# Reordering the seam between the attention loop and the FFN loop, and running the last FFN pair in halves

## The chip, the cores and the metric

The kernel runs on one core of a Trainium2 chip. Its time is that of one execution on the device, in microseconds (us); the median of three runs is given. One further execution was recorded by the hardware profiler: all rows of the trace come from it. The engines are PE (TensorE), DVE (VectorE), ACT (ScalarE), POOL (GpSimd) and SP (SyncE, which here only issues DMAs).

## The reference, cut to what matters

```python
x = x + xattn(layernorm(x), token_ids, ctx, ctx, ctx)   # 2048 tokens of 512; 4 experts by token id
x = x + ffn(layernorm(x), w1, b1, ln_g, ln_b, w2, b2)
# xattn, expert e: silu(h @ ctx[e].T) * (h @ ctx[e].T) @ ctx[e]
# ffn:
h = gelu(silu(bitlinear(x, w1, b1)))                     # 512 -> 2048
h = layer_norm(h, ln_g, ln_b)                            # over 2048
return bitlinear(h, w2, b2)                              # 2048 -> 512
# bitlinear: rms_norm and 8-bit quantisation of each row, ternary weights, then a matmul
```

## The kernel before, in words

The 2048 tokens are sorted by expert and lie in 16 tiles of 128 rows. The kernel has two stages.

The first is a loop of 21 steps over 19 units (a tile with one expert; a tile that holds two experts gives two units). In a step PE makes the first product of unit i and the second product of unit i-1 (L1084). DVE adds the result to x (L888), takes LayerNorm statistics, centres the row into `q_row` (L902), takes its largest value and the factor `qmul` (L937). POOL quantises the row (L433), PE transposes it (L1099), and DVE copies it out of PSUM as `q1T` (L873). In the last steps PE begins the FFN: `first_half(t, h)` makes half of z of tile t (four banks of PSUM hold one z), eight matmuls (L1118) and two bias matmuls (L1123).

Between the loops stands the seam. The bias rows of the tiles 8 to 15 need 1/scale of their rows: DVE computes it (`inverses`, `inverse_rests`, L855 to L864), PE transposes it (`inverse_rows`, L1105) and DVE copies it out (`evacuate_inverses`, L869). Before, all three stand between the last `evacuate_q` and the first `centre`. SP loads two broadcast rows: `g_bc` once the first products are done, and `b_bc` (L355), with the last transposed piece of W2 behind it (L337), once the second products of all units are done (semaphore `mm2`). `centre(1)` writes where that last piece was read from, and so waits for it. POOL's last bias load, `residual(3)` (L412), stands in POOL's order after the quantisation of tile 15.

The second stage is a loop over 8 pairs of tiles A and B, one order written out by hand for each engine:

- ACT: SiLU of z (L547, two halves a tile), GELU (L599, with a table load), the squares for the variance (`variance`, L605) and for the mean square (`mean_square`, L612).
- POOL: rstd of LayerNorm (`norm3`, L452 and L454), rstd of the rms (`norm4`, L458 and L460), quantisation (`quantise2`, L464), the indirect DMA that stores the tile (`store`, L468).
- DVE: `centre` (L960, L965), `scale_shift` (L972), `largest` (L976), the small factors (L981 to L988), `evacuate_q2` (L955), `output` (L996).
- PE: 16 transposes (`transpose_q2`, L1186), 16 matmuls (`second_product`, L1193), and z of later tiles between them.

In a DVE round `output` of the pair before stands between the two `scale_shift` and after the last factor. `o_sb` has one buffer for each tile of a pair, so `output(t)` waits until the store of tile t-2 has landed. After the last round nothing is left for PE but the transposes and the second products of the tiles 14 and 15.

Of the kernel before, what the change touches and what calls it, by code (L numbers as in the profile page):

```python
# [18 lines left out]
F16 = mybir.dt.float16  # L19
# [28 lines left out]
def build(nc, x, itok, ctx, w1, b1, ln_g, ln_b, w2, b2, out):  # L48
# [7 lines left out]
    with stack:  # L56
# [3 lines left out]
        def sem(name):  # L60
            return stack.enter_context(nc.semaphore(name))
# [175 lines left out]
        ps_t2 = bank(4, 2).bitcast(F16)  # L237
        ps_o = [bank(6), bank(7)]

        tok_in, b1_in = sem("tok_in"), sem("b1_in")  # L240
        ctx_in = [sem(f"ctx_in{e}") for e in range(E)]
        w_in = [sem("w1_in"), sem("w2_in")]
# [24 lines left out]
        cen_ok, nrm_ok, ssr_ok, ve4_ok, rms_ok = (sem(n) for n in ("cen_ok", "nrm_ok", "ssr_ok", "ve4_ok", "rms_ok"))  # L267
        am2_ok, amr2_ok, amrec2_ok, a2_ok, qmul2_ok = (sem(n) for n in ("am2_ok", "amr2_ok", "amrec2_ok", "a2_ok", "qmul2_ok"))
        q2_ok, tr2, q2T_ok, mmo, o_ok = (sem(n) for n in ("q2_ok", "tr2", "q2T_ok", "mmo", "o_ok"))

        CONSTS = 12
        HEAD = 8
# [31 lines left out]
        def slot_x(j):  # L304
            return x_slots[:, j * D:(j + 1) * D]
# [6 lines left out]
        def apart(eng, *waits):  # L312
            for w, v in waits:
                after(eng, w, v)
            eng.nop(nofuse=True)

        block = stack.enter_context(nc.Block())

# [42 lines left out]
        def _(pool):  # L361
# [88 lines left out]
            def norm3(t, p):  # L450
                apart(pool, (ssq_ok, t + 1))
                nc.gpsimd.tensor_scalar(ve3[:, p:p + 1], ssq[:, p:p + 1], 1.0 / F, EPS, ALU.mult, ALU.add).then_inc(ve3_ok, 1)  # L452
                pool.wait_ge(ve3_ok, t + 1)
                nc.gpsimd.tensor_tensor(rstd3[:, p:p + 1], ve3[:, p:p + 1], neghalf[:, 0:1], ALU.pow).then_inc(rstd3_ok, 1)  # L454
# [7 lines left out]
            def quantise2(t, p):  # L462
                apart(pool, (qmul2_ok, t + 1), (tr2, t - 1))
                nc.gpsimd.tensor_scalar(q2[p], nrm[p], qmul2[:, p:p + 1], MAGIC + HALF_BITS, ALU.mult, ALU.add).then_inc(q2_ok, 1)  # L464

            def store(t, p):
                pool.wait_ge(o_ok, t + 1)
                nc.gpsimd.indirect_dma_start(  # L468
                    out=out_rows, out_offset=bass.IndirectOffsetOnAxis(ap=gidx[:, t:t + 1], axis=0),
                    in_=o_sb[p], in_offset=None, bounds_check=TOKENS - 1, oob_is_err=False,  # L470
                ).then_inc(stored[p], 16)

            residual(T // 4 - 1)
            for n in range(PAIRS):
                A, B = 2 * n, 2 * n + 1
                norm3(A, 0)
                norm3(B, 1)
                if n:
                    store(A - 2, 0)
                norm4(A, 0)  # L480
                norm4(B, 1)
                quantise2(A, 0)
                quantise2(B, 1)
                if n:
                    store(B - 2, 1)
# [4 lines left out]
        def _(act):  # L490
# [117 lines left out]
            def mean_square(t, p):  # L608
                act.wait_ge(nrm_ok, t + 1)
                after(act, ssr_ok, t)  # L610
                act.wait_ge(ssq_ok, t - p + 2)
                nc.scalar.activation(squares, nrm[p], ACT.Square, accum_out=ssr[:, p:p + 1]).then_inc(ssr_ok, 1)  # L612
# [14 lines left out]
                    variance(2 * n + p, p)  # L627
            for p in range(2):
                mean_square(T - 2 + p, p)

        @block.vector
        def _(dve):
# [238 lines left out]
            def evacuate_q(j):  # L871
                dve.wait_ge(trq, j + 1)
                nc.vector.tensor_scalar(q1T[:, j * D:(j + 1) * D], ps_q, -HALF_BIAS, None, ALU.add).then_inc(q1T_ok, 1)  # L873

            def step(i):
# [21 lines left out]
                if slot(j):  # L897
                    apart(dve, (rq_ok, j - 1), (xc_ok, j - 1), (ln2_st, j + 1))
                    nc.vector.bn_aggr(mv2[:, jp, :], st2[:, :]).then_inc(ln2_mv, 1)
                    dve.wait_ge(ln2_mv, j + 1)  # L900
                    after(dve, trq, j - 1)
                    nc.vector.tensor_tensor(q_row[:, jp, :], slot_x(j), mv2[:, jp, 0:1].broadcast_to([P, D]),  # L902
                                            ALU.subtract).then_inc(xc_ok, 1)
                if i == FIRST_INV + 2:
                    evacuate_inverses(0)
                if i == ROUND0:
# [39 lines left out]
                if slot(j - 1):  # L946
                    evacuate_q(j - 1)

            for i in range(STEPS):
                step(i)  # L950

            def evacuate_q2(t, p):
                dve.wait_ge(tr2, t + 1)
                after(dve, mmo, t - 1)
# [36 lines left out]
            def output(t, p):  # L991
                dve.wait_ge(mmo, t + 1)
                dve.wait_ge(res_ok[t // 4], 16)
                dve.wait_ge(a2_ok, t + 1)
                after(dve, stored[p], 8 * (t - p))
                nc.vector.scalar_tensor_tensor(o_sb[p], ps_o[p], a2[:, t % 4:t % 4 + 1], slot_x(t), ALU.mult, ALU.add).then_inc(o_ok, 1)  # L996

            evacuate_q(T - 1)
            inverses(1)
            inverse_rests(1)  # L1000
            evacuate_inverses(1)
            dve.wait_ge(ln_g_in, 16)
            for n in range(PAIRS):
                A, B = 2 * n, 2 * n + 1
                centre(A, 0)
                centre(B, 1)
                if n:
                    evacuate_q2(B - 2, 1)
                scale_shift(A, 0)
                if n:  # L1010
                    output(A - 2, 0)
                scale_shift(B, 1)
                largest(A, 0)
                row_scale(A, 0)
                quant_scale(A, 0)
                largest(B, 1)
                row_scale(B, 1)
                quant_scale(B, 1)
                if n:
                    output(B - 2, 1)  # L1020
                evacuate_q2(A, 0)
            evacuate_q2(T - 1, 1)
            output(T - 2, 0)
            output(T - 1, 1)

# [1 line left out]
        def _(pe):  # L1027
# [103 lines left out]
            def step(i):  # L1131
                p = i % 2
                if unit(i):
                    off, at = expert_at(i), slot_at(i)

                    def h_of(n):
                        return hT[:, bass.ds(at + n * P, P)]

                    if i < 4:
                        pe.wait_ge(ct_hi, 2 * i + 2)  # L1140
                        pe.wait_ge(ct_lo, 2 * i + 2)
                    if slot(i):
                        pe.wait_ge(hT_ok, i + 1)
                    after(pe, g_ok, i - 1)
                    product(ps_s[p], h_of, off, (0, 1))
                if unit(i - 1):
                    pe.wait_ge(glo_ok, i)
                    after(pe, gT_ok, i - 1)
                    halves_T(ps_g, g_half, trg)
                if unit(i):  # L1150
                    product(ps_s[p], h_of, off, (2,)).then_inc(mm1, 1)
                if slot(i + 1):
                    transpose_h(i + 1)
                if i < 2:
                    ctx_T(i + 2, 0)
                    ctx_T(i + 2, 1)
                if slot(i - 6):
                    transpose_q(i - 6)
                if unit(i - 1):
                    goff = expert_at(i - 1)  # L1160
                    if i == 1:
                        pe.wait_ge(ct_hi, 2 * E - 1)
                    if i == 2:
                        pe.wait_ge(ct_lo, 2 * E - 1)
                    pe.wait_ge(gT_ok, i)
                    after(pe, x1_ok, i - 2)
                    product(ps_y[1 - p], lambda n: gT[:, n * P:(n + 1) * P], goff, range(3)).then_inc(mm2, 1)
                if i == FIRST_INV + 1:
                    inverse_rows(0)
                if i == MEAN:  # L1170
                    pe.wait_ge(asum_ok, 1)
                    nc.tensor.matmul(ps_ws, ones_f[:, :], asum2[:, :], start=True, stop=True).then_inc(wsum, 1)

                if i == UNITS - 1:
                    first_half(0, 0)
                if i == UNITS:
                    first_half(0, 1)

            for i in range(STEPS):
                step(i)  # L1180
# [12 lines left out]
                    last = nc.tensor.matmul(ps_o[p], q2T[p][:, k * P:(k + 1) * P], w2T[:, k, :], start=(k == 0), stop=(k == KF - 1))  # L1193
                last.then_inc(mmo, 1)

            first_half(1, 0)
            transpose_q(T - 1)
            first_half(1, 1)
            first_product(2)
            inverse_rows(1)  # L1200
            pe.wait_ge(inv_rows_ok, 4)
            first_product(3)
            for part in range(2):
                pe.wait_ge(wT_in[1][part], 16 * PIECES // 2)
            for n in range(PAIRS):
                A, B = 2 * n, 2 * n + 1
                if n < PAIRS - 2:
                    first_half(A + 4, 0)
                transpose_q2(A, 0)
                if n < PAIRS - 2:  # L1210
                    first_half(A + 4, 1)
                transpose_q2(B, 1)
                second_product(A, 0)
                if n < PAIRS - 2:
                    first_product(B + 4)
                second_product(B, 1)


# [24 lines left out]
```

## Time and profile before

| | |
|---|---|
| median of 3 runs | 365.94 us (365.35 to 366.01) |
| the profiled execution | 365.66 us, of which the span from the first to the last instruction is 363.9 us |
| mean granted TensorE clock over the span | 0.957 of full speed |
| busy, share of the span | PE 79%, DVE 82%, ACT 76%, POOL 59% |

The span is what the trace shows; 1.8 us of the execution lie around it. A share over the whole span mixes the two loops, the seam and the end, which have different limits, so the stretches are read one by one.

### The profile page before, as it was taken

How to read it: one execution, taken by the hardware profiler on the slowest of the kernel's cores; microseconds unless marked ns; L12 is line 12 of the kernel's file. 1: busy time of each engine (PE TensorE's matmuls, PEld its weight loads, DVE VectorE, ACT ScalarE, POOL GpSimd, SP SyncE). 2: the span in 40 equal slices, each digit the busy share in tenths (PEclk: the TensorE clock that was granted, in tenths of full speed). 3: DMA queues.
4: the chain of work that ended last, by engine and by line, in shares of the span. 5: the costliest groups of instructions: out<-in, count | busy, mean ns of one | idle time of the engine just before them, and what ended most of it. 6: DMA issues, size and time to landing. Idle time of an engine off the chain costs nothing.

```text
span 363.9 us, 6163 instructions
## 1 busy us (share of the span) xinstructions
PE 286.1 (79%) x1802; PEld 144.7 (40%) x1802; DVE 299.9 (82%) x509; ACT 275.9 (76%) x302; POOL 215.7 (59%) x262
## 2 busy tenths in 40 slices
PE   0336779889989989979881899989797979768283
PEld 0224445445546544434330244435353534334141
DVE  5759874589998898999838899999999999999931
ACT  3855865999886668646679899999999999995300
POOL 3462375456776888666516556657575657486722
PEclk9999899999999999999995889999999999999669
DMA  6916979200051089349990000000000100000001
GB/s 221 329 38 198 380 268 357 63 3 0 2 101 17 3 143 145 64 82 182 217 216 2 3 0 29 31 29 31 29 31 2 51 9 29 31 29 29 30 31 58
DMA packets 27151, 31.92 MB, mean 88 GB/s; under 512 B 18144, under 2 KB 18160, under 8 KB 26352
## 3 DMA queue, kind: packets, MB, share of 16 engines
q1 hardware_dynamic: 22448, 18.94, 18.6%
q0 software_dynamic: 4672, 12.59, 13.9%
q8 instruction: 17, 0.28, 0.3%
q14 instruction: 14, 0.11, 0.1%
HBM read 23.09 MB, written 4.19 MB: 75 GB/s over the span
## 4 chain that ended last, share of the span: by engine, by line
PE 39%; DVE 27%; issue 15%; POOL 9%; ACT 6%; DVEq 1%; POOLq 0%; ACTq 0%
PE ps L1084 14%; PE ps L1118 9%; PE ps L1193 8%; DVE stage L972 5%; DVE pair_s L976 4%; PE ps L1186 3%; PE ps L1048 2%; POOL stage L464 2%; DVE q_row L902 2%; POOL stage L445 2%; POOL h_buf L437 2%; PE ps L1123 1%; DVE stage L955 1%; ACT ct L519 1%; DVE x_slots L888 1%
## 5 line engine op out<-in xcount | busy, mean ns | idle before, releaser
L1118 PE MATMUL ps<-halves,q1T 128*128 128x512 f16 x256 | 64.0, 395 | 19.2 <-issue 10.3
L1084 PE MATMUL ps<-ct,hT 128*128 x228 | 56.7, 386 | 5.9 <-issue 3.6
L1193 PE MATMUL ps<-halves,stage 128*128 128x512 f16 x256 | 59.8, 389 | 1.2 <-DVE stage L955 1.2
L1084 PE MATMUL ps<-ct,gT 128*128 x228 | 52.4, 380 | 3.9 <-ACT gT L562 2.8
L468 POOL DMA_INDIRECT out_dram<-ct,gidx x16 | 27.9, 1744 | 35.9 <-DVE ct L996 34.8
L1118 PEld LDWEIGHTS ps<-halves,q1T 128*128 128x128 f16 x256 | 24.1, 101 | 50.9 <-issue 28.1
L547 ACT ACTIVATE stage<-ps,a 128x1024 f32<-128x1024 f32 x32 | 34.6, 1104 | 7.3 <-PE ps L1123 7.2
L972 DVE SCALAR_TENSOR_TENSOR stage<-stage,pair_s,ct 128x2048 f32<-128x2048 f32 x16 | 37.5, 2343 | 1.2 <-POOL pair_s L454 1.2
L965 DVE SCALAR_TENSOR_TENSOR stage<-stage,pair_s,hT 128x2048 f32<-128x2048 f32 x16 | 37.6, 2353 | 0.6
L1193 PEld LDWEIGHTS ps<-halves,stage 128*128 128x128 f16 x256 | 24.7, 100 | 31.2 <-issue 4.1
L976 DVE TENSOR_REDUCE pair_s<-stage 128x1 f32<-128x2048 f32 x16 | 36.4, 2277 | 0.0
L464 POOL TENSOR_SCALAR stage<-stage,pair_s 128x2048 f32<-128x2048 f32 x16 | 31.6, 1978 | 7.9 <-DVE pair_s L988 7.2
L612 ACT ACTIVATE ct<-stage 128x2048 bf16<-128x2048 f32 x16 | 30.6, 1910 | 5.9 <-DVE stage L972 5.9
L605 ACT ACTIVATE ct<-stage,pair_s 128x2048 bf16<-128x2048 f32 x16 | 32.0, 2000 | 2.8 <-DVE pair_s L960 2.5
L1084 PEld LDWEIGHTS ps<-ct,hT 128*128 x228 | 21.7, 99 | 29.1 <-issue 11.0
L1084 PEld LDWEIGHTS ps<-ct,gT 128*128 128x128 f16 x228 | 22.0, 97 | 27.3 <-issue 6.1
L562 ACT ACTIVATE gT<-ps 128x1024 f16<-128x1024 f16 x19 | 19.3, 1016 | 16.3 <-PE ps L1048 16.2
L599 ACT ACTIVATE stage<-stage 128x2048 f32<-128x2048 f32 x16 | 30.5, 1908 | 0.1
L1186 PE MATMUL ps<-ident,stage 128*128 128x128 f16 x256 | 18.8, 232 | 13.0 <-POOL stage L464 11.6
L433 POOL TENSOR_SCALAR q_row<-q_row,qmul 128x512 f32<-128x512 f32 x16 | 15.7, 982 | 17.2 <-DVE qmul L937 17.2
L955 DVE TENSOR_SCALAR stage<-ps 128x2048 f16<-128x2048 f16 x16 | 19.5, 1221 | 6.2 <-PE ps L1186 6.2
L387 POOL DMA_INDIRECT x_slots<-in_x_dram,gidx x16 | 16.0, 1001 | 13.6 <-DVE gidx L694 9.0
(174 smaller groups left out, 572.8 us busy)
## 6 DMA issues: line engine op xcount, KB each, us to landing
stage<-in_L_ffn_w_dram SPq DMA_DIRECT2D x2, 4096.0 KB, 15.2
stage<-in_ctx_dram SPq DMA_DIRECT2D x4, 1024.0 KB, 8.9
x_slots<-in_L_ffn_b_dram POOLq DMA_DIRECT2D x4, 1024.0 KB, 9.9
hT<-in_L_ffn_ln_g_dram SPq DMA_DIRECT2D x1, 1024.0 KB, 7.6
ct<-in_L_ffn_ln_b_dram SPq DMA_DIRECT2D x1, 1024.0 KB, 7.7
x_slots<-in_x_dram,gidx POOLq DMA_INDIRECT x16, 3.7
out_dram<-ct,gidx POOLq DMA_INDIRECT x16, 4.1
halves<-stage SPq DMA_TRANSPOSE x14, 3.3
```

The source lines that it names most:

```text
L464: nc.gpsimd.tensor_scalar(q2[p], nrm[p], qmul2[:, p:p + 1], MAGIC + HALF_BITS, ALU.mult, ALU.add).then_inc(q2_ok, 1)
L547: nc.scalar.activation(hid[p][:, part], ps_z[:, part], ACT.Silu, scale=a1[:, t:t + 1]).then_inc(act_ok, 1)
L599: nc.scalar.activation(hid[p], hid[p], ACT.Gelu, accum_out=hsum[:, p:p + 1]).then_inc(gelu_ok, 1)
L605: nc.scalar.activation(squares, hid[p], ACT.Square, bias=negmu[:, p:p + 1], accum_out=ssq[:, p:p + 1]).then_inc(ssq_ok, 1)
L612: nc.scalar.activation(squares, nrm[p], ACT.Square, accum_out=ssr[:, p:p + 1]).then_inc(ssr_ok, 1)
L965: nc.vector.scalar_tensor_tensor(nrm[p], hid[p], negmu[:, p:p + 1], g_bc, ALU.add, ALU.mult).then_inc(cen_ok, 1)
L972: nc.vector.scalar_tensor_tensor(nrm[p], nrm[p], rstd3[:, p:p + 1], b_bc, ALU.mult, ALU.add).then_inc(nrm_ok, 1)
L976: nc.vector.tensor_reduce(am2[:, p:p + 1], nrm[p], AX.X, ALU.max, apply_absolute_value=True).then_inc(am2_ok, 1)
L1084: last = nc.tensor.matmul(dst, lhsT(a * KD + k), ct[:, bass.ds(off + (b * KD + k) * D, D)], start=(n == 0 and k == 0), stop=(n == 2 and k ...
L1118: nc.tensor.matmul(bank(n), q1T[:, t * D + k * P:t * D + (k + 1) * P], w1T[:, n * 4:(n + 1) * 4, k, :], start=(k == 0), stop=False)
L1186: last = nc.tensor.transpose(ps_t2[:, k * P:(k + 1) * P], q2_half[p][:, k * P:(k + 1) * P], ident[:, :])
L1193: last = nc.tensor.matmul(ps_o[p], q2T[p][:, k * P:(k + 1) * P], w2T[:, k, :], start=(k == 0), stop=(k == KF - 1))
```

## The change

It has four parts.

1. PE: the second half of z of tile 0 and both halves of z of tile 1 stand before the second product of the last unit, and no longer after it.
2. DVE: `centre(0)` moves into the last step, between the centring of tile 15's row and its largest value; `centre(1)` stands before the last `evacuate_q`. `inverses` and `inverse_rests` of the tiles 8 to 15 move to the end of the first pair's round, before `evacuate_q2(0)`; `evacuate_inverses` moves to the second round, between the two `centre`. PE's `inverse_rows(1)` moves behind `transpose_q2(0)`.
3. The last pair: DVE makes both `scale_shift` and all factors before `output(12)` and `output(13)`; POOL makes `norm4` before the two stores and puts them behind the quantisation.
4. The last pair again: each tile is quantised, transposed and multiplied in two halves of 1024 columns, in banks that z no longer needs; ACT copies tile 14's transposes out of PSUM, DVE those of tile 15.

The core of the diff:

```diff
 # PE, in step(i), ahead of the second product of unit i-1
+if i == UNITS:
+    pe.wait_ge(gT_ok, UNITS)
+    first_half(0, 1)
+    first_product(1)
...
-if i == UNITS:
-    first_half(0, 1)
 # PE, after the loop
-first_half(1, 0)
+first_product(2)
 transpose_q(T - 1)
-first_half(1, 1)
-first_product(2)
-inverse_rows(1)
-pe.wait_ge(inv_rows_ok, 4)
 first_product(3)
 # PE, last pair
+transpose_part(0, 0)
+transpose_part(0, 1)
+second_part(0, 0)
+transpose_part(1, 0)
+transpose_part(1, 1)
+second_part(0, 1)
+second_part(1, 0)
+second_part(1, 1)
 # DVE, in step(i), behind the centring of row j
+if i == UNITS + 1:
+    dve.wait_ge(ln_g_in, 16)
+    centre(0, 0)
 # DVE, after the loop
+centre(1, 1)
 evacuate_q(T - 1)
-inverses(1)
-inverse_rests(1)
-evacuate_inverses(1)
-dve.wait_ge(ln_g_in, 16)
 for n in range(PAIRS):
-    centre(A, 0)
-    centre(B, 1)
     if n:
+        centre(A, 0)
+        if n == 1:
+            evacuate_inverses(1)
+        centre(B, 1)
         evacuate_q2(B - 2, 1)
+    if n == PAIRS - 1:
+        scale_shift(A, 0)
+        scale_shift(B, 1)
+        for p in range(2):
+            largest(A + p, p)
+            row_scale(A + p, p)
+            quant_scale(A + p, p)
+        break
...
+    else:
+        inverses(1)
+        inverse_rests(1)
     evacuate_q2(A, 0)
-evacuate_q2(T - 1, 1)
+output(T - 4, 0)
+output(T - 3, 1)
+for h in range(2):
+    dve.wait_ge(tr2_part, h + 3)
+    nc.vector.tensor_scalar(q2T[1][:, part_of(h)], ps_t2_end[1][:, part_of(h)], -HALF_BIAS, None, ALU.add).then_inc(q2T_15, 1)
 # ACT, at the end
+act.wait_ge(mmo, T - 2)
+for h in range(2):
+    act.wait_ge(tr2_part, h + 1)
+    nc.scalar.activation(q2T[0][:, part_of(h)], ps_t2_end[0][:, part_of(h)], ACT.Copy, bias=-HALF_BIAS).then_inc(q2T_14, 1)
 # POOL, last pair
+if n == PAIRS - 1:
+    norm4(A, 0)
+    norm4(B, 1)
+    quantise2_parts(A, 0)
+    quantise2_parts(B, 1)
+    store(A - 2, 0)
+    store(B - 2, 1)
+    break
```

## Rows read from the trace of the kernel before

**Rows 1.** Busy time by stretch: length, five engines, granted clock, DMA share, GB/s.

```profile
250.09:269.00 18.91, 16.98 (x103) 7.78 (x102) 18.24 (x21) 18.22 (x19) 12.03 (x13) 1.00 0.08 29
...
337.00:348.70 11.70, 3.59 (x33) 3.29 (x33) 9.15 (x13) 2.68 (x4) 8.88 (x8) 0.59 0.08 32
```

**Rows 2.** The chain that ended last, 335 us to the end: start, length, what.

```profile
335.64 0.66 DVE ct L996
...
341.74 1.98 POOL stage L464
...
343.77 1.90 PE ps L1186 x16
...
345.70 1.23 DVE stage L955
...
347.07 1.86 PE ps L1186 x16
348.93 8.93 PE ps L1193 x32
...
357.89 0.76 DVE ct L996
```

**Rows 3.** Timeline at the last unit and the seam: start, length, engine, line, operation.

```profile
172.84 1.02 ACT L562 ACTIVATE gT<-ps 128x1024 f16<-128x1024 f16 x1 [0.90 <-PE ps L1048]
...
174.00 2.76 PE L1084 MATMUL ps<-ct,gT 128*128 x12 [0.97 <-ACT gT L562]
...
177.23 0.75 DVE L888 SCALAR_TENSOR_TENSOR x_slots<-ps,slot_c,x_slots 128x512 f32 x1 [0.50 <-PE ps L1084]
...
178.97 1.89 PE L1118 MATMUL ps<-halves,q1T 128*128 128x512 f16 x8
...
181.09 0.21 DVE L937 TENSOR_SCALAR qmul<-amrec,rq 128x1 f32<-128x1 f32 x1
...
182.14 1.31 POOL L412 DMA_DIRECT2D x_slots<-in_L_ffn_b_dram  x1
...
183.03 0.42 DVE L855 TENSOR_SCALAR a<-amr,wmean 128x8 f32<-128x8 f32 x1
...
184.56 0.18 DVE L864 CAST a1s<-a1r 128x8 bf16<-128x8 f32 x1
...
185.93 1.28 ACT L599 ACT_TABLE_LOAD   x1
...
187.22 1.91 ACT L599 ACTIVATE stage<-stage 128x2048 f32<-128x2048 f32 x1
...
189.58 1.39 DVE L869 COPY silu<-ps 6x1024 bf16<-6x1024 bf16 x2 [4.83 <-PE ps L1105]
```

**Rows 4.** The two loads held back until the second products are done: landing times.

```profile
ct<-in_L_ffn_ln_b_dram SPq DMA_DIRECT2D x1, 1024.0 KB, 7.7
...
DMA to landing us min/median/max: 6.8/8.0/9.2
```

**Rows 5.** Timeline of the first pair: DVE beside POOL, and the wait at its end.

```profile
196.44 2.35 DVE L972 SCALAR_TENSOR_TENSOR stage<-stage,pair_s,ct 128x2048 f32<-128x2048 f32 x1 [0.46 <-POOL pair_s L454]
196.49 2.35 POOL L452 TENSOR_SCALAR pair_s<-pair_s 128x1 f32<-128x1 f32 x1
...
209.83 1.22 DVE L955 TENSOR_SCALAR stage<-ps 128x2048 f16<-128x2048 f16 x1 [2.04 <-PE ps L1186]
```

**Rows 6.** Timeline: PE's first work after a long idle; the last quantisation and store.

```profile
198.41 3.57 PE L1118 MATMUL ps<-halves,q1T 128*128 128x512 f16 x8 [8.87 <-ACT stage L547]
...
344.70 1.97 POOL L464 TENSOR_SCALAR stage<-stage,pair_s 128x2048 f32<-128x2048 f32 x1 [0.98 <-DVE pair_s L988]
...
359.43 0.97 POOL L468 DMA_INDIRECT out_dram<-ct,gidx  x1 [2.48 <-DVE ct L996]
```

**Rows 7.** Stretches of 0.5 us in which the clock rose; columns as in Rows 1.

```profile
202.50:203.00 0.50, 0.50 (x5) 0.19 (x4) 0.50 (x1) 0.36 (x1) 0.04 (x1) 0.82 0.00 0
...
352.50:353.00 0.50, 0.50 (x3) 0.21 (x2) 0.00 (x0) 0.00 (x0) 0.00 (x0) 0.63 0.00 0
```

More of the change, by code:

```diff
@@ L238, in build @@
         ps_o = [bank(6), bank(7)]
+        ps_o_end = [bank(2), bank(3)]
+        ps_t2_end = [bank(4, 2).bitcast(F16), bank(0, 2).bitcast(F16)]
         tok_in, b1_in = sem("tok_in"), sem("b1_in")
@@ L269, in build @@
         q2_ok, tr2, q2T_ok, mmo, o_ok = (sem(n) for n in ("q2_ok", "tr2", "q2T_ok", "mmo", "o_ok"))
+        q2_part, tr2_part, q2T_14, q2T_15 = (sem(n) for n in ("q2_part", "tr2_part", "q2T_14", "q2T_15"))
         CONSTS = 12
@@ L315, in apart, with part_of @@
             eng.nop(nofuse=True)
+        def part_of(h):
+            return slice(h * F // 2, (h + 1) * F // 2)
         block = stack.enter_context(nc.Block())
@@ L464, in quantise2, with quantise2_parts @@
                 nc.gpsimd.tensor_scalar(q2[p], nrm[p], qmul2[:, p:p + 1], MAGIC + HALF_BITS, ALU.mult, ALU.add).then_inc(q2_ok, 1)
+            def quantise2_parts(t, p):
+                apart(pool, (qmul2_ok, t + 1), (tr2, t - 1))
+                for h in range(2):
+                    nc.gpsimd.tensor_scalar(q2[p][:, part_of(h)], nrm[p][:, part_of(h)], qmul2[:, p:p + 1], MAGIC + HALF_BITS,
+                                            ALU.mult, ALU.add).then_inc(q2_part, 1)
             def store(t, p):
@@ L947, in step @@
                     evacuate_q(j - 1)
-            for i in range(STEPS):
-                step(i)
             def evacuate_q2(t, p):
@@ L995, in output @@
                 after(dve, stored[p], 8 * (t - p))
-                nc.vector.scalar_tensor_tensor(o_sb[p], ps_o[p], a2[:, t % 4:t % 4 + 1], slot_x(t), ALU.mult, ALU.add).then_inc(o_ok, 1)
+                nc.vector.scalar_tensor_tensor(o_sb[p], (ps_o_end if t >= T - 2 else ps_o)[p], a2[:, t % 4:t % 4 + 1], slot_x(t), ALU.mult, ALU.add).then_inc(o_ok, 1)
+            for i in range(STEPS):
+                step(i)
+            centre(1, 1)
             evacuate_q(T - 1)
-            inverses(1)
-            inverse_rests(1)
-            evacuate_inverses(1)
-            dve.wait_ge(ln_g_in, 16)
             for n in range(PAIRS):
                 A, B = 2 * n, 2 * n + 1
-                centre(A, 0)
-                centre(B, 1)
                 if n:
+                    centre(A, 0)
+                    if n == 1:
+                        evacuate_inverses(1)
+                    centre(B, 1)
                     evacuate_q2(B - 2, 1)
+                if n == PAIRS - 1:
[6 more added lines that the diff above has]
+                    break
                 scale_shift(A, 0)
@@ L1020, in _ @@
                     output(B - 2, 1)
+                else:
+                    inverses(1)
+                    inverse_rests(1)
                 evacuate_q2(A, 0)
-            evacuate_q2(T - 1, 1)
+            output(T - 4, 0)
+            output(T - 3, 1)
+            for h in range(2):
+                dve.wait_ge(tr2_part, h + 3)
+                nc.vector.tensor_scalar(q2T[1][:, part_of(h)], ps_t2_end[1][:, part_of(h)], -HALF_BIAS, None, ALU.add).then_inc(q2T_15, 1)
             output(T - 2, 0)
@@ L1204, in _, with transpose_part, second_part @@
                 pe.wait_ge(wT_in[1][part], 16 * PIECES // 2)
+            def transpose_part(p, h):
+                pe.wait_ge(q2_part, 2 * p + h + 1)
+                for k in range(h * KF // 2, (h + 1) * KF // 2):
+                    last = nc.tensor.transpose(ps_t2_end[p][:, k * P:(k + 1) * P], q2_half[p][:, k * P:(k + 1) * P], ident[:, :])
+                last.then_inc(tr2_part, 1)
+            def second_part(p, h):
+                pe.wait_ge(q2T_15 if p else q2T_14, h + 1)
+                for k in range(h * KF // 2, (h + 1) * KF // 2):
+                    last = nc.tensor.matmul(ps_o_end[p], q2T[p][:, k * P:(k + 1) * P], w2T[:, k, :], start=(k == 0), stop=(k == KF - 1))
+                if h:
+                    last.then_inc(mmo, 1)
             for n in range(PAIRS):
                 A, B = 2 * n, 2 * n + 1
+                if n == PAIRS - 1:
+                    pe.wait_ge(q2T_ok, T - 2)
+                    pe.wait_ge(act_ok, 2 * T)
+                    transpose_part(0, 0)
[6 more added lines that the diff above has]
+                    second_part(1, 1)
+                    break
                 if n < PAIRS - 2:
@@ L1209, in _ @@
                 transpose_q2(A, 0)
+                if n == 0:
+                    inverse_rows(1)
                 if n < PAIRS - 2:
@@ L1215, in _ @@
                     first_product(B + 4)
+                if n == 0:
+                    pe.wait_ge(inv_rows_ok, 4)
                 second_product(B, 1)
```

## Prediction

> **What bounds the kernel now.** I read the busy time by stretch first, since the shares of the page mix stages. In a round of the pair loop DVE works 18.24 of 18.91 us and the granted clock is full; at the end, from 337.0 to 348.7, PE works 3.59 of 11.7 us at 0.59 of the clock [rows 1]. So the loop of pairs is DVE's, and what is off DVE's list there buys nothing unless it shortens DVE's list; the end belongs to a chain that passes from engine to engine. That chain I read next: quantise (1.98 us on POOL), transpose (1.90), evacuate (1.23), transpose again (1.86), 32 matmuls (8.93), output, store [rows 2]. Each of these steps waits for the whole of the one before. The third view is the timeline of the seam, where one looks for what DVE waits for between the last unit (177.23) and the first centre (191.0, where the copy of the inverse rows ends): the copy alone waited 4.83 us for PE [rows 3]. Last come the landing times of the two loads that the second products hold back [rows 4].
>
> **The end (parts 3 and 4).** Times are on the clock of the trace.
>
> - `output(12)` no longer stands ahead of the second `scale_shift`: what follows on DVE comes 0.66 us earlier [rows 2]. The quantisation, at 341.74 before, starts at 341.1. POOL's `norm4(15)` ahead of it hangs on the same shift and moves with it.
> - The first half of the quantisation takes half of 1.98 and some 0.05 for a second issue: it ends at 342.1. Eight transposes, half of 1.90, end at 343.1. ACT's copy of 128x1024 from PSUM has a row of its own shape, 1.02 us [rows 3]: 344.2. The first matmul runs at 344.3, where it stood at 348.93 [rows 2].
> - The second half of tile 14 (quantised to 343.1, transposed to 344.1, copied to 345.2) and tile 15 (quantised from 344.70 - 0.66 = 344.0 to 346.1 [rows 6]) come while PE is in the first eight matmuls, so PE has no gap from 344.3 on. It still owes 32 matmuls and 16 transposes. At 1.2 GHz a matmul takes 0.43 us (8 in 3.57 less the last's fall-off [rows 6]) and eight take 3.42; at 2.4 GHz the row of eight gives 1.89 with its tail, 1.76 net [rows 3]. Eight transposes take 0.95 slow, and some 0.5 fast as half of that. The sum is 4 x 3.42 + 2 x 0.95 = 15.6 us all slow, 4 x 1.76 + 2 x 0.5 = 8.0 all fast.
> - When does the clock rise? Before, PE took up work for good at 347.07 and the clock rose at about 352.8, 5.7 later; after the idle stretch ahead of 198.41 it rose at about 202.6, 4.2 later [rows 2, 6, 7]. Now PE begins at 342.1 and is unbroken from 344.3: between 342.1 + 4.2 = 346.3 and 344.3 + 5.7 = 350.0. I take the middle, 348. Then 3.7 of 15.6 is done slow, and the rest takes 0.763 x 8.0 = 6.1: the matmuls end at 354.1, where they ended at 357.86. Gain 3.7. With the early rise it is 4.5, with the late one 2.7; if the clock rises no earlier than before, at 352.85, 8.55 of 15.6 is done by then and the end is 356.5: gain 1.4.
> - The covers. DVE's copy of tile 15's first half (half of 1.23) hides behind eight matmuls of tile 14; if that cover went, 0.6 is added. The stores of 12 and 13, issued before at 337 and 347, go behind the quantisation: about 346.2 and 347.3, at 0.97 each [rows 6]. `output(14)` and `output(15)` wait until these have landed; with the last store's issue and landing taking under 4.5 together (359.43 to the end of the span at 363.9), that is by 351 and 352, ahead of 354.1. If it came later, each us would count in full. From the last matmul on nothing changes: 357.86 to 363.9 was 6.0 and stays.
>
> **The seam (parts 1 and 2).** PE's three halves of z take the place of the second product. A half takes 1.89 and its bias matmuls 0.3, 2.2 in all [rows 3]: from 174.0, 6.6 us, so the second product runs from 180.6 to 183.3, and x of the last unit comes at 183.7 instead of 177.23. Queued behind that on DVE stand tile 15's statistics, centring, largest value and `qmul`; for `qmul` wait POOL's quantisation and behind it `residual(3)` and `norm3`. What comes earlier is ACT: z of tile 1 is whole at 180.6, the last SiLU half (taken as long as the copy of that shape, 1.02) ends near 181.7, the table load takes 1.28 and GELU 1.91, so GELU(0) starts near 183.1 (before 187.22) and is done at 185.1.
>
> - From x to the end of `qmul` DVE took 4.1 us (177.23 to 181.30 [rows 3]). `centre(0)` now stands in the middle of that, at about 186, behind GELU(0)'s end, so GELU is no wait; a centre takes 2.35 (the same shape as in [rows 5]) and 0.2 for its small factor. `qmul` ends at 183.7 + 4.1 + 2.5 = 190.3, `evacuate_q(14)` by 190.8, and `centre(1)` could run from 190.9.
> - It writes where the last piece of W2 is read from. That piece and `b_bc` were sent off as the second products ended, at 176.8; now at 183.3. The landings took 7.7 and 9.2 [rows 4], so `b_bc` is there at 191.0 and the piece at about 192.9. `centre(1)` waits some 2 us and runs from 192.9 to 195.3: a wait that the trace of before does not have. Its bounds are 190.9 (the queue is emptier now) and 194.
> - `evacuate_q(15)` ends at 195.7, and `scale_shift(0)` runs from 195.9 where it stood at 196.44 [rows 5]. The upper bound is POOL: `residual(3)` (1.31 [rows 3]) and the two small instructions of `norm3(0)`, for which I put 0.8, if they can only begin as `centre(1)` ends, give 197.4. The lower is 193.7, if neither the piece nor POOL holds it.
> - Why POOL can be held: its tiny L452 took 2.35 us beside DVE's 2.35 us L972, from the same moment [rows 5]. The Trainium skill, "SBUF — State Buffer", section "Who interferes with whom", says why: a VectorE instruction with two SBUF inputs and a GpSimd one that reads SBUF exclude each other for a whole instruction, and the row agrees. By that rule the moved centres, which have two SBUF inputs, speak against this change, since they now lie beside POOL's work on tile 15; by a reading in which they overlapped freely the seam would come out near the lower bound.
> - `inverses` and the rests run for 1.7 us (183.03 to 184.74) and go to the end of the first round, where DVE waited 2.04 [rows 3, 5]. That wait would have shrunk with ACT being 2 us ahead, so the two share it; I take the first `evacuate_q2` at 209.0 for 209.83, a gain of 0.8. If the cover were gone altogether, 1.7 is added.
> - `evacuate_inverses`, 1.39 [rows 3], goes into the second round, where DVE is full: it costs 1.39 there. Before it stood on the path too, but inside the time DVE would have waited for GELU anyway.
> - PE's `inverse_rows(1)` costs 0.6 in the first round, hidden by DVE's centres of that time; if not, 0.6.
>
> Sum of the seam: -0.8 + 1.39 = +0.6, a small loss. With the lower bound (2 us better) it is -1.4; with the upper one +2.1. What DVE gains or loses here passes through six full rounds unchanged to the end.
>
> **The sum.** -3.7 + 0.6 = -3.1 on the profiled execution's 365.66, so 362.6. The median of the runs is 0.28 above that execution; I put the forecast at 362.6, between the sum and the sum on the median (362.8).
>
> **The rivals.**
>
> - *The clock stays low.* The end gains only 1.4 because the clock rises no earlier than 352.85: 365.7 - 1.4 + 0.6 = 364.9. For it: from 343.77 to 347 PE was at work on and off before, and the clock did not rise. Against it: PE is now unbroken from 344.3.
> - *The seam gains as well.* The last piece lands early and POOL's norms slip between DVE's instructions: -3.7 - 1.4 = 360.6. For it: at 183 these two loads are the last that SP has to send. Against it: [rows 5].
> - *Slower.* The last piece of W2 decides: it is sent 6.5 us later, DVE stands at `centre(1)` until it lands, and every us of that is carried through the full rounds. The forecast has 9.2 for it. The gain of the end is used up when it lands 3.1 later than forecast, at 196, and at 198 the kernel takes 367.6. Against it: the longest landing of these transposes is that 9.2, and it stood behind more traffic.
> - *No change worth measuring.* The seam loses its 2.1 and the clock stays low: +0.7, 366.4 at most, or a gain under 0.7.
>
> **How the numbers follow.** 0.2% is 0.7 us, about what a measurement of this kernel can tell from no change. Forecast 0.61, its own range 361 to 364.4; clock stays low 0.14; seam gains too 0.12; slower 0.06; no change 0.07. The low-clock case lies at 364.9 and a third of it within 0.7 of the median. So faster 0.61 + 0.12 + 0.10 = 0.83, same 0.11, slower 0.06. The range for 8 in 10 leaves out the slower cases, most of no change and the outer half of the best case: 360.6 to 365.
>
> **What would show it.** The end is right if 3.2 us pass from the start of tile 14's quantisation to the first matmul on it (7.2 before), and 10 from there to the last output (8.96 before, with fewer instructions in between). The seam is right if the last unit's x comes 6.5 us later, `centre(1)` shows a wait with no engine behind it, the first round's 2.04 wait is gone and the second round is 1.4 longer. I am wrong if PE has gaps among the last 32 matmuls, if the outputs of 14 and 15 wait for stores, or if the start of the first `scale_shift` moves by over 2 us.

## The result and the profile after

The change takes the kernel from 365.98 us (365.35 to 367.6, 4 runs) to 362.46 us (361.38 to 362.93, 4 runs); ratio 0.9878, with a 95% interval of 0.9845 to 0.991. Measured again beside later kernels it gave 361.36 against 366.75, ratio 0.9849 (0.9819 to 0.9879). The forecast was 362.6. The number was met, but its sum was not: -3.1 us is a ratio of 0.9915, outside both intervals, though only just outside the first. Over all later runs the kernel before lies near 366.9, an us above the three runs that the forecast started from. By the two ratios the change gained 4.5 to 5.5 us (the medians differ by 3.5 and 5.4), and part of that has the other sign than one step said. Runs of one and the same kernel lie up to 2.8 us apart (365.48 to 368.3 for the kernel before), so parts of an us or less are read from stretches of the profiles.

The profiled execution after took 362.93 us, with a span of 361.1. It cannot be laid over the one before clock to clock: the last `gT` copy, the last thing ahead of the changed code, began at 172.84 before and at 175.50 after. So times below count from that copy.

The seam in the profile after (timeline: start, length, engine, line, operation):

```profile
175.50 1.02 ACT L585 ACTIVATE gT<-ps 128x1024 f16<-128x1024 f16 x1 [0.90 <-PE ps L1091]
...
183.04 2.76 PE L1127 MATMUL ps<-ct,gT 128*128 x12
...
185.63 1.91 ACT L622 ACTIVATE stage<-stage 128x2048 f32<-128x2048 f32 x1
...
185.94 0.75 DVE L915 SCALAR_TENSOR_TENSOR x_slots<-ps,slot_c,x_slots 128x512 f32 x1 [6.55 <-PE ps L1127]
186.23 1.24 SPq L346 DMA_TRANSPOSE halves<-stage  x1
...
188.62 2.36 DVE L992 SCALAR_TENSOR_TENSOR stage<-stage,pair_s,hT 128x2048 f32<-128x2048 f32 x1
...
192.59 0.69 POOL L442 TENSOR_SCALAR q_row<-q_row,qmul 128x512 f32<-128x512 f32 x1 [3.39 <-DVE qmul L967]
192.64 0.14 DVE L987 TENSOR_SCALAR pair_s<-pair_s 128x1 f32<-128x1 f32 x1
...
192.82 2.60 DVE L992 SCALAR_TENSOR_TENSOR stage<-stage,pair_s,hT 128x2048 f32<-128x2048 f32 x1
193.23 1.32 POOL L421 DMA_DIRECT2D x_slots<-in_L_ffn_b_dram  x1
...
194.64 0.83 POOL L461 TENSOR_SCALAR pair_s<-pair_s 128x1 f32<-128x1 f32 x1
...
196.15 2.35 DVE L999 SCALAR_TENSOR_TENSOR stage<-stage,pair_s,ct 128x2048 f32<-128x2048 f32 x1 [0.39 <-POOL pair_s L463]
196.20 2.35 POOL L461 TENSOR_SCALAR pair_s<-pair_s 128x1 f32<-128x1 f32 x1
...
205.54 4.09 POOL L473 TENSOR_SCALAR stage<-stage,pair_s 128x2048 f32<-128x2048 f32 x2
...
207.41 0.22 DVE L882 TENSOR_SCALAR a<-amr,wmean 128x8 f32<-128x8 f32 x1
...
207.90 1.77 DVE L884 CAST a1s<-a1i 128x24 bf16<-128x24 f32 x1
...
210.41 1.22 DVE L982 TENSOR_SCALAR stage<-ps 128x2048 f16<-128x2048 f16 x1
...
213.99 1.38 DVE L896 COPY silu<-ps 6x1024 bf16<-6x1024 bf16 x2
```

And the landing of that last piece of W2, sent at 186.23 (us to landing):

```profile
DMA to landing us min/median/max: 6.0/6.0/6.0
```

The second product now stands behind z, and x of the last unit comes 10.4 us after the copy (4.4 before, [rows 3]). Yet the first `scale_shift` (L999, at 196.15) starts 20.65 after it, where it was 23.60 [rows 5]: 2.95 earlier. `centre(1)` at 192.82 has no wait in front of it; the piece was there at 192.2. By the first `evacuate_q2` (L982, 210.41) only 2.1 of the 2.95 are left: the 2.04 wait of [rows 5] is gone, but the moved inverses (207.41 to 210.51) took 3.1 us, 1.77 of them in one cast of 24 columns. Beside it stands POOL's L473, the quantisation, which ended at 209.63; the cast ended at 209.67. In the second round DVE then has the copy of the inverse rows (L896, 1.38 us), and the second `evacuate_q2` comes 42.37 us after the `gT` copy for 43.03 before: 0.7 of the gain is left.

The end (the same columns):

```profile
342.75 2.22 POOL L478 TENSOR_SCALAR stage<-stage,pair_s 128x1024 f32<-128x1024 f32 x2
...
344.01 2.05 PE L1249 MATMUL ps<-ident,stage 128*128 128x128 f16 x16 [5.27 <-POOL stage L478]
...
345.12 2.00 ACT L656 ACTIVATE stage<-ps 128x1024 f16<-128x1024 f16 x2 [3.50 <-PE ps L1249]
...
346.20 2.76 PE L1255 MATMUL ps<-halves,stage 128*128 128x512 f16 x8
...
348.43 1.05 POOL L483 DMA_INDIRECT out_dram<-ct,gidx  x1 [0.17 <-issue]
...
348.79 1.06 PE L1249 MATMUL ps<-ident,stage 128*128 128x128 f16 x16
...
349.69 5.34 PE L1255 MATMUL ps<-halves,stage 128*128 128x512 f16 x24
...
353.40 0.75 DVE L1023 SCALAR_TENSOR_TENSOR ct<-ps,pair_s,x_slots 128x512 f32<-128x512 f32 x1 [2.68 <-DMA out_dram<-ct,gidx]
...
355.07 0.75 DVE L1023 SCALAR_TENSOR_TENSOR ct<-ps,pair_s,x_slots 128x512 f32<-128x512 f32 x1 [0.91 <-PE ps L1255]
...
356.61 0.97 POOL L483 DMA_INDIRECT out_dram<-ct,gidx  x1 [0.69 <-issue]
```

The granted clock where it rose (stretch, length, five engines, clock, DMA):

```profile
347.50:348.00 0.50, 0.50 (x3) 0.22 (x2) 0.00 (x0) 0.00 (x0) 0.50 (x1) 0.52 0.00 0
348.00:348.50 0.50, 0.50 (x4) 0.22 (x3) 0.00 (x0) 0.00 (x0) 0.33 (x2) 1.00 0.00 0
```

From tile 14's quantisation (342.75) to the first matmul on it (346.20) pass 3.45 us, where it was 7.2 [rows 2]. PE has no gap from there to 355.03, and the last output follows at once. The clock rose at 348.0.

Three spans put the whole together: from the last `gT` copy to `evacuate_q2(13)`, from there to the end of the span, and the sum. All are differences of two times in the profiles. The kernels from a1 on are described below.

| kernel | last gT at | to the first `scale_shift` | to `evacuate_q2(13)` | from there to the end | sum |
|---|---|---|---|---|---|
| before, first profile | 172.84 | 23.60 | 159.33 | 31.73 | 191.06 |
| before, second profile (e1) | 175.43 | 23.40 | 159.08 | 31.49 | 190.57 |
| the change, first profile | 175.50 | 20.65 | 158.34 | 27.26 | 185.60 |
| the change, second profile (d1) | 175.64 | 20.65 | 158.35 | 27.41 | 185.76 |
| a1, the end alone | 175.09 | 23.46 | 159.21 | 28.30 | 187.51 |
| a2, the seam alone | 174.84 | 20.65 | 158.46 | 30.90 | 189.36 |
| a3, inverses ahead | 175.31 | 24.22 | 158.04 | 27.25 | 185.29 |
| a4, end unsplit | 175.15 | 20.65 | 158.36 | 29.69 | 188.05 |
| a5, PE's order alone | 175.17 | 25.55 | 161.29 | 27.34 | 188.63 |
| b1, own outputs | 174.89 | 20.66 | 158.36 | 28.55 | 186.91 |
| b2, warm | 174.73 | 20.65 | 158.35 | 26.32 | 184.67 |
| b3, inverses split | 174.89 | 21.62 | 156.48 | 27.13 | 183.61 |
| c1, all | 174.87 | 21.62 | 157.35 | 25.88 | 183.23 |
| c2, c1 not warm | 174.75 | 21.62 | 156.50 | 27.15 | 183.65 |

### The profile page after: what moved, and what is told of

Read it like the earlier page. It is cut to its first block, busy times and chain, and to the rows that moved or that the text cites. A ratio compares the mean times of both kernels' runs of the same rounds, so it can differ in the third digit from the quotient of the medians.

```text
span 361.1 us, 6163 instructions
## 1 busy us (share of the span) xinstructions
PE 287.6 (80%) x1802; PEld 145.5 (40%) x1802; DVE 300.3 (83%) x509; ACT 277.8 (77%) x304; POOL 212.1 (59%) x264
## 4 chain that ended last, share of the span: by engine, by line
PE 44%; DVE 25%; issue 12%; POOL 9%; ACT 4%; DMA 4%; DVEq 1%; POOLq 0%; SPq 0%; ACTq 0%
PE ps L1127 16%; PE ps L1161 10%; PE ps L1238 8%; DVE pair_s L1003 5%; DVE stage L999 4%; PE ps L1091 2%; PE ps L1231 2%; DMA stage<-in_ctx_dram 2%; PE ps L1110 2%; PE ps L1166 2%; POOL stage L454 2%; POOL h_buf L446 2%; DMA out_dram<-ct,gidx 1%; DVE halves L792 1%; DVE q_row L929 1%
## 5 line engine op out<-in xcount | busy, mean ns | idle before, releaser
L1127 PE MATMUL ps<-ct,gT 128*128 x228 | 53.2, 383 | 2.6 <-ACT gT L585 1.9
L1238 PE MATMUL ps<-halves,stage 128*128 128x512 f16 x224 | 50.7, 379 | 1.2 <-DVE stage L982 1.2
L483 POOL DMA_INDIRECT out_dram<-ct,gidx x16 | 26.5, 1654 | 28.2 <-DVE ct L1023 26.0
L999 DVE SCALAR_TENSOR_TENSOR stage<-stage,pair_s,ct 128x2048 f32<-128x2048 f32 x16 | 37.4, 2344 | 1.1 <-POOL pair_s L463 1.1
L473 POOL TENSOR_SCALAR stage<-stage,pair_s 128x2048 f32<-128x2048 f32 x14 | 27.7, 1977 | 6.9 <-DVE pair_s L1015 5.9
L1238 PEld LDWEIGHTS ps<-halves,stage 128*128 128x128 f16 x224 | 21.1, 98 | 26.2 <-DVE stage L982 1.7
L442 POOL TENSOR_SCALAR q_row<-q_row,qmul 128x512 f32<-128x512 f32 x16 | 15.7, 983 | 19.5 <-DVE qmul L967 19.5
L536 ACT ACTIVATE hT<-ps 128x1024 f16<-128x1024 f16 x16 | 16.3, 1020 | 9.7 <-PE ps L1091 9.7
L951 DVE SCALAR_TENSOR_TENSOR g<-ps,slot_c,silu 128x512 f32<-128x512 f32 x19 | 14.2, 749 | 10.1 <-ACT silu L590 9.9
```

What stands on the lines that cost most here:

```text
L483: nc.gpsimd.indirect_dma_start(out=out_rows, out_offset=bass.IndirectOffsetOnAxis(ap=gidx[:, t:t + 1], axis=0), in_=o_sb[p], in_offset=Non ...
L999: nc.vector.scalar_tensor_tensor(nrm[p], nrm[p], rstd3[:, p:p + 1], b_bc, ALU.mult, ALU.add).then_inc(nrm_ok, 1)
L1127: last = nc.tensor.matmul(dst, lhsT(a * KD + k), ct[:, bass.ds(off + (b * KD + k) * D, D)], start=(n == 0 and k == 0), stop=(n == 2 and k ...
```

## The experiments

**e1, the kernel before once more**, no edit. 

> The kernel before once more, with a profile of its own. In its first profile the last gT copy began at 172.8 us, in the profiles of all changed kernels at 174.7 to 175.6, though the first loop's code is the same. Theory: chance of the execution; this profile begins it anywhere from 172.5 to 176, and 191 us later the span ends, as in the first profile, to within 1. Rival: the changed kernels begin the seam 2 to 2.7 us later because of something in the change; then it is 172.8 again, within 0.3.

Its profile has the copy at 175.43, so the 2.6 us are chance of the execution and not the change (what in the first loop makes them isn't settled: the granted clock dips at other places there, 0.78 from 40 to 48 us in the first profile of before and 0.70 from 52 to 56 in that of the change, but four kernels without such dips, a2, b2, b3 and c2, begin at 174.7 to 174.9 as well). The ratio to the other runs of before was 1.0001 (0.998 to 1.0023).

**a1, parts 3 and 4 alone; a2, parts 1 and 2 alone.** a1 has PE, DVE and their inverses at the seam as before; a2 has the last pair as before.

> Parts 3 and 4 (the end) alone, the seam as before. Theory: the end is worth 4.5 us, since in the profile of the change the stretch from the last evacuate_q2 of tile 13 to the end of the span is 27.3 us where it was 31.7: some 361.5 against 366.0, ratio 0.988. Rival (the recorded forecast): the end is worth 3.7, ratio 0.990, 362.2. If the end alone gives under 2.5, the profile's reading of the end is wrong.

> Parts 1 and 2 (the seam) alone, the end as before. Theory: the seam gains 1.0 us, as the profile of the change shows from the last unit's gT to the evacuate_q2 of tile 2: some 365.0, ratio 0.997. Rival (the recorded forecast): it loses 0.6, ratio 1.002, because centre(1) waits 2 us for the last piece of W2. The profile tells: the first scale_shift about 20.6 us after the last gT copy in the theory (before: 23.6), 23 in the rival.

a1: 0.9897 (0.9862 to 0.9933), 3.8 us of 366.9. The interval holds the forecast's 0.990 and the theory's 0.988 alike. In the profiles the end of a1 is 3.2 to 3.4 us shorter than in the two profiles of before, that of the change 4.1 to 4.5. So the end is worth what the forecast said, within its range. a2: 0.9972 (0.9948 to 0.9996), a gain of 1.0; its stretch to `evacuate_q2(13)` is 0.6 to 0.9 shorter than before. The seam gains where a loss of 0.6 was forecast (1.002, outside the interval); the first `scale_shift` came 20.65 us after the copy, to the hundredth as in the whole change.

a1's end took 28.3 us against 27.3 in the change, by the clock: PE's first transposes ran from 344.48, and the clock rose at 350.5, 6.0 us later, where in the change it rose 4.0 us after them. The first eight matmuls took 3.60 us, not 2.76. The last line is a stretch with the clock in its third column from the end: 0.52 over the half us means that it rose just before 350.5.

```profile
344.48 2.04 PE L1246 MATMUL ps<-ident,stage 128*128 128x128 f16 x16 [4.98 <-POOL stage L478]
346.66 3.60 PE L1252 MATMUL ps<-halves,stage 128*128 128x512 f16 x8
...
350.00:350.50 0.50, 0.50 (x6) 0.45 (x5) 0.00 (x0) 0.00 (x0) 0.24 (x1) 0.52 0.00 0
```

**d1, the change again**, no edit. 

> The change itself once more, beside the others. Theory: 0.988 of before, and the same seam and end as in its first profile, while the first loop, which the change leaves alone, may begin the seam up to 2.7 us earlier or later. If the ratio differs by more than 0.003 from the sum of its two halves measured apart (0.9897 and 0.9972), the halves help or hinder each other. Rival (the recorded forecast's own sum): 0.9915.

0.9849; the ratios of a1 and a2 multiply to 0.9869. The two parts neither help nor hinder each other within the measurement.

**a4, part 3 without part 4.**

```diff
-quantise2_parts(A, 0); quantise2_parts(B, 1)
+quantise2(A, 0); quantise2(B, 1)
 # DVE
 output(T - 4, 0)
+evacuate_q2(T - 2, 0)
 output(T - 3, 1)
-for h in range(2): ...
+evacuate_q2(T - 1, 1)
 # PE: the loop's own order for the last pair; ACT: no copies
```

> The change with part 3 kept and part 4 undone: the last pair is reordered, but each tile is quantised, transposed, copied and multiplied whole, with one PSUM area and DVE for both copies. Theory: the reorder alone is worth what the second scale_shift gains, 0.7 us, and the halves with their two areas are worth 3.8: about 366.0 - 1.0 - 0.7 = 364.3. Rival: most of the end's gain is the reorder (outputs and stores off the path), 362 to 363.

0.9946 (0.9923 to 0.9968). From `evacuate_q2(13)` to the end 29.69 us, 1.2 to 2.0 below the three profiles with the old end, and 1.1 to 2.6 above the seven with the new end and no added matmuls, which spread with the rise of the clock. By the ratios the reorder is worth 1.0 (a2's 0.9972 to 0.9946) and the halves 2.5 (to 0.9879 for a3, which has the new end and was measured beside a4). So the reorder is worth more than the 0.7 and the halves less than the 3.8 that were expected; by the ratios the halves are the larger part.

**b1, own buffers for the last two outputs.**

```diff
+o_last = [hid[n][:, 0:D] for n in range(2)]
 # output: for t >= T - 2 write o_last[p], without the wait for stored[p]
```

> The change, but the outputs of the tiles 14 and 15 go to two buffers of their own (the hidden rows, free by then), so they don't wait until the stores of 12 and 13 have landed. In the change output(14) sat 2.7 us on that landing (store issued at 348.4, landed 4.9 later). Theory: this wait is beside the path, since output(15) waits for PE; no difference, ratio to the change 1.000 within 0.002. Rival: the stores moved behind the quantisation are what ends the kernel, as the chain of the change says; then 1 us or more is gained.

0.9869 (0.9835 to 0.9903): no difference that can be told, but the interval is 2.5 us wide and doesn't shut the rival out. The profiles do. The chain that ended last in the change runs through the store of tile 12 (issued at 348.43, 4.85 us to its landing) and `output(14)`. Yet `output(15)` waits for PE after that, and the last store starts 1.54 us after `output(15)` (355.07 to 356.61), exactly as in a1 and b1 (356.54 to 358.08 and 355.73 to 357.27), where neither output waits for a store. So the wait of 2.7 us was there and cost nothing. In b1's profile the last outputs wait for PE alone:

```profile
352.27 0.75 DVE L1027 SCALAR_TENSOR_TENSOR stage<-ps,pair_s,x_slots 128x512 f32<-128x512 f32 x1 [0.89 <-PE ps L1259]
355.73 0.75 DVE L1027 SCALAR_TENSOR_TENSOR stage<-ps,pair_s,x_slots 128x512 f32<-128x512 f32 x1 [2.70 <-PE ps L1259]
```

**b2, 22 matmuls in PE's idle time ahead of the end.** Their results are not used.

```diff
 pe.wait_ge(act_ok, 2 * T)
+for k in range(22):
+    nc.tensor.matmul(bank(k % 4), q1T[:, k * P:(k + 1) * P], w1T[:, 0:4, k % KD, :], start=True, stop=True)
 transpose_part(0, 0)
```

> The change, with 22 matmuls added on PE in its idle time between the second product of tile 13 and the transposes of tile 14 (their results are not used). Theory: the low clock costs the end: in the change PE ran its first 4 us of it, from 344.0 to 348.0, at 1.2 GHz, and the added work keeps it at 2.4. Then eight matmuls take 1.8 instead of 2.8 to 3.4, and after that the quantisation of tile 15 is late next: the end comes about 1 us earlier, up to 2 where the clock rises late. Rival: the chain through POOL and ACT sets the end and PE has slack: under 0.4 us.

0.984 (0.9815 to 0.9865). The timeline of b2:

```profile
337.82 4.91 PE L1265 MATMUL ps<-halves,q1T 128*128 128x512 f16 x22
...
343.16 0.62 PE L1249 MATMUL ps<-ident,stage 128*128 128x128 f16 x8 [0.43 <-POOL stage L478]
...
344.96 1.90 PE L1255 MATMUL ps<-halves,stage 128*128 128x512 f16 x8
...
347.56 0.62 PE L1249 MATMUL ps<-ident,stage 128*128 128x128 f16 x8 [0.26 <-POOL stage L478]
348.02 5.34 PE L1255 MATMUL ps<-halves,stage 128*128 128x512 f16 x24
```

The first eight matmuls take 1.90 and no longer 2.65 to 3.60, and the end 26.32 us instead of the 27.13 to 28.55 of the seven profiles without the added matmuls. After them PE waits 0.26 us for POOL: tile 15's quantisation is late next, as expected. The ratio alone doesn't part b2 from the change (0.9849 when measured again); the end's length does, and c1 beside c2 below.

**a3, inverses, rows and copy ahead of the first `scale_shift`.**

```diff
 centre(1, 1)
 evacuate_q(T - 1)
+inverses(1); inverse_rests(1); evacuate_inverses(1)
...
-else: inverses(1); inverse_rests(1)      # end of the first round
-if n == 1: evacuate_inverses(1)          # second round
 # PE: inverse_rows(1) behind transpose_q(T - 1)
```

> The change, but inverses, inverse_rests and evacuate_inverses stand between the last evacuate_q and the first scale_shift, and inverse_rows behind transpose_q(15). Theory: moving them into the rounds bought little: they cost 3.1 + 1.4 us of DVE there, of which the old wait covers 2.0; ahead of the loop they cost about 3.4 and the wait for PE's transposes. Within 0.5 us of the change. Rival: their new places hide them, and ahead of the loop they cost 2 us or more, ratio to the change 1.006 or above.

0.9879 (0.9856 to 0.9903), 158.04 us to `evacuate_q2(13)` for 158.34: no loss. Moving the inverses to the places that the change gave them bought nothing.

**b3, each of the three in a place where DVE waits or POOL doesn't read.**

```diff
 centre(1, 1)
 evacuate_q(T - 1)
+inverses(1); inverse_rests(1)
...
-else: inverses(1); inverse_rests(1)      # end of the first round
+else: evacuate_inverses(1)
-if n == 1: evacuate_inverses(1)          # second round
 # PE: inverse_rows(1) behind transpose_q(T - 1)
```

> The change, with inverses and rests ahead of the first scale_shift (no POOL reader beside them), inverse_rows behind transpose_q(15) where PE idles, and evacuate_inverses at the end of the first round, where DVE waits for the transposes. Theory: the 1.77 us of one small cast and the 1.39 of the copy in a full round are what the moved inverses cost; in these places the small instructions take 1.5 and the copy is hidden: the evacuate_q2 of tile 1, 42.4 us after the last gT in the change, comes at 39.5 to 40.5; 2 to 3 us faster than the change, 360. Rival: DVE's round is as long whatever the place, since what waits is POOL's and ACT's chain of the first pair: within 0.7 us of the change.

0.9843 (0.982 to 0.9867); `evacuate_q2(1)` came 40.1 us after the copy as expected, and the stretch to `evacuate_q2(13)` is 1.9 shorter than in the change. The expected 2 to 3 us don't show in the ratio, which doesn't part b3 from the change (0.9878 and 0.9849); the stretch does. c2 and c1 have the same code up to there, and theirs is 1.8 and 1.0 shorter. The same cast in b3, the copy, and what is left of the wait:

```profile
195.56 0.18 DVE L884 CAST a1s<-a1i 128x24 bf16<-128x24 f32 x1
...
206.97 1.38 DVE L896 COPY silu<-ps 6x1024 bf16<-6x1024 bf16 x2
208.99 1.22 DVE L982 TENSOR_SCALAR stage<-ps 128x2048 f16<-128x2048 f16 x1 [0.64 <-PE ps L1230]
```

**a5, PE's order without DVE's.** As a3, and `centre(0)`, `centre(1)` back in the first round.

> The change with part 2 undone on DVE: no centre moved, inverses and their copy between the last evacuate_q and the first centre; PE has z ahead of the last unit's second product, and inverse_rows behind transpose_q(15). Theory: PE's order alone loses, since x of the last unit is 6 us late and everything up to the first centre hangs on it: the first scale_shift 25.3 us after the last gT (20.65 in the change, 23.6 before), about 2 us slower than the change. Rival: PE's order brings the gain of the seam by itself, as GELU comes 4 us earlier: within 0.7 of the change.

0.9959 (0.9936 to 0.9983), the first `scale_shift` at 25.55, and 161.3 us to `evacuate_q2(13)`: 2.9 worse than the change and 2.0 worse than before. PE's order alone loses. a3 differs from a5 only in the place of the two centres and is 3.25 shorter to `evacuate_q2(13)` (158.04 for 161.29): it is their place that turns the loss into a gain. They don't fill the wait for the late x, which leaves DVE idle for 6.54 us in a5 and 6.55 in the change; they stand behind it.

**c1 and c2, the best together.** c1 has the edits of b3, b2 and b1, and in the last pair

```diff
 transpose_part(1, 0)
-transpose_part(1, 1)
 second_part(0, 1)
+transpose_part(1, 1)
 second_part(1, 0)
```

c2 is c1 without the 22 matmuls.

> The change with the three that seemed to pay: inverses split over the waits as in b3, 22 added matmuls ahead of the end as in b2, buffers of their own for the last two outputs, and in the last pair the first eight transposes of tile 15, then the second half of tile 14, then the last eight transposes. Theory: the gains lie in different stretches and add up, 2.2 + 1.0 + 0.3 us against the change: ratio to before 0.978 to 0.980. Rival: with PE fast the end hangs on POOL's quantisation of tile 15 and on the stores' landing, so no more than the split is left: 0.9835.

> As c1, without the 22 added matmuls: what the clock is worth in the end once the rest is in place. Theory: 1.0 to 1.5 us slower than c1, with the first matmuls of the last pair at 1.2 GHz. Rival: within 0.4 of c1.

c1: 359.55 us, 0.9801 (0.9773 to 0.9829), the fastest of all: the slowest of its five runs, 359.88, lies below the fastest of the change's six measured beside it, 360.41. Its median is 1.8 us below the change's, not the 3.5 to which the theory added the gains up. c2: 360.81, 0.9839 (0.9808 to 0.9869). The clock is worth 1.3 us, in the end (25.88 against 27.15) as in the medians. The sums in the table differ by only 0.4, as c1's profile lost 0.85 elsewhere: in its second round the clock was low where PE made z (eight matmuls from 216.93 took 3.56 us, not 1.89), and DVE waited 2.24 us for PE's transposes, for 0.78 in c2. The code is the same there.

## Why the prediction met its number, and where its steps missed

**The end: held.** The forecast put the gain at 3.7, between 2.7 and 4.5; a1 measured 3.8 by its ratio (2.5 to 5.1) and 3.2 to 3.4 by its profile, the change 4.1 to 4.5 by its two. Step by step: 3.45 us from the quantisation to the first matmul for 3.2 (a half of it takes 1.11, not 1.04, and ACT's two copies 1.00 each); from there to the last output 8.87, 9.88 and 10.12 us (the change, a1, b1) for 9.8. What spreads these is the rise of the clock, 4.0, 6.0 and 6.5 us after the first transposes; 5.9 was taken. Why the same code gets the high clock sooner or later stays open. PE had no gap, as said.

**The covers: one missed, without a price.** "That is by 351 and 352, ahead of 354.1": the store of tile 12 landed at 353.3, which is 177.8 us after the `gT` copy, where the forecast's 351 is 178.2. So the landing was right. But it was held against 354.1, the end of the last matmul, and tile 14's product is done sixteen matmuls earlier. `output(14)` needs only that, and waited for the landing; DVE stood idle for 2.68 us. b1 shows that nothing hung on it.

**The seam: its sign was wrong.** The steps up to `centre(0)` held: GELU(0) 10.1 us after the copy for 10.3, x 10.4 for 10.9, `centre(0)` 13.1 for 13.2. Then "`centre(1)` waits some 2 us" failed. The landing was taken at 9.2 [rows 4] and took 6.0; the piece was there 0.6 us before DVE came for it. At its old place it took 9.2, 7.5 and 7.2 us (before, e1, a1), at its new one 5.6 to 6.3 in all eleven profiles. At 177.18, when it was sent before, `g_bc` and the piece ahead of it were still under way, landing at 180.8 and 181.7; when the change sent it, at 186.23, both had landed (182.2 and 183.3), and only `b_bc` was ahead. That the fuller queue made the difference fits these times, but no run varies the queue alone. The step had the lower bound for this, "the queue is emptier now", and chose the other end. So the first `scale_shift` came 2.4 us earlier than forecast.

What followed took most of it back. The copy of the inverse rows cost the second round 1.4, as said. "`inverses` and the rests run for 1.7 us": they took 3.1, since the cast stood 1.77 us beside POOL's quantisation. The first `evacuate_q2` came 2.1 us earlier all the same, for the 0.8 of the forecast. The mechanism is the one named for the centres, at an instruction for which it wasn't counted. a2 shows the same cast at 1.76, a3 and b3 at 0.18. The Trainium skill, "SBUF — State Buffer", section "Who interferes with whom", lists `cast` among the instructions that can take the port pair shared with GpSimd; the rows agree. `centre(1)` took 0.25 longer (2.60 for 2.35) beside POOL's 0.69 us L442, where POOL came first; that this is the same lock is likely and not tested. And one part of the forecast's upper bound came true: `residual(3)` ran beside `centre(1)`, but `norm3(0)` (L461) ended only with it. That cost DVE 0.39. Together these are some 0.6 us, far less than the 3.25 by which a3 and a5 differ for the place of the centres.

The sum of the seam came out at -0.9 (159.2 to 158.35; a2: -1.0 by its ratio) for +0.6. With the end's 3.8 that makes 4.7, and 4.8 to 5.5 between the profiles. That the forecast's place, 362.6, was right is luck: it began at 365.66, where the kernel before more often takes 366.9, and its gain of 3.1 was too small by 1.4 or more. The two errors cancel. Of its own signs of error two showed: the first `scale_shift` moved by over 2 us (2.95), and `output(14)` waited for a store.

## What to carry to other kernels

A chain at the end, where engines hand over to each other, is worth cutting in halves even if PE's work stays the same; what it then still costs is the low clock after the idle time before it, and here 22 matmuls put into that idle time bought back 1.3 us. A landing time read from a trace belongs to its place in that trace: here the same load, sent later, landed in 6.0 us instead of 7.2 to 9.2, so both ends belong in the range. Small instructions moved into a wait must be priced with what the other engines do during that wait: here a cast took ten times its length in one place and its own 0.18 us in another. And a time that is met proves no sum: here the starting point and the gain were both off.

## What was not expected of the hardware

A VectorE cast of 128x24 elements took 1.77 us beside a GpSimd tensor_scalar and 0.18 without one. The first loop, with the same code, came to its last `gT` copy at 174.7 to 175.6 us in thirteen of the fourteen profiles and at 172.8 in one; what sets it stays open.
